# Two layers of attention, scans and experts on one core: sends in halves, scan weights requested a stage ahead, banks released singly

## What was changed

In the experts of layer 0 the rows of an item are scaled and sent in two halves, the send one step earlier (lag 2, was 3); the first item starts when two of the three weight matrices are split; the load of x is cut at 112 of 123 partitions; the bias rows are loaded after the first x. The scaled rows and the raw weights live in a room that the scans' decays use later. In the first routing the products that fold the attention's weights are issued in three parts between the routing's own. The combination fills and rounds its rows of the last slots in parts. The scans' weights and constants are requested in the stage before (`ScanLoads`: in the second routing, and in item 4 of the experts of layer 1), and are rounded and split in three groups of columns; the chain that makes the step sizes of the tokens is moved into the pipeline's sixth step, its reciprocal becomes an exponential on ScalarE. Within the scans the two banks of the decay sums and of the state's products are handed over one by one, and chunk 0 of x is projected at the early place of its step.

```diff
-                    beside.on_tensor(pe)
+                    beside.turn_on_tensor(pe)
                 pe.wait_ge(made, 4 + choices + segments)
                 for k in range(choices):
+                    if beside and k:
+                        beside.lines_on_tensor(pe)
...
+                if beside:
+                    beside.join_on_tensor(pe)
...
+        EVEN = GP // 16 * 16
...
+                    rest = row + SUB * EVEN if isinstance(row, int) else sp.snap(row + SUB * EVEN)
                     sp.wait_ge(turned.sem, turned.at(it.g - 2))
                     Carrier.carry(sp)
                     sp.wait_ge(known.sem, known.at(it.g - 2))
                     Carrier.carry(sp)
-                    sp.dma_start(x_in[it.s][0:GP], buf[bass.ds(row, GR), :].rearrange("(p t) d -> p t d", t=SUB)).then_inc(x_loaded[it.s], 16)
+                    sp.dma_start(x_in[it.s][0:EVEN], buf[bass.ds(row, SUB * EVEN), :].rearrange("(p t) d -> p t d", t=SUB)).then_inc(x_loaded[it.s], 16)
+                    sp.dma_start(x_in[it.s][EVEN:GP], buf[bass.ds(rest, GR - SUB * EVEN), :].rearrange("(p t) d -> p t d", t=SUB)).then_inc(x_loaded[it.s], 16)
+                    if first(it):
+                        sp.dma_start(rows_b[:], bias_rows.rearrange("p (e d) -> p e d", e=E0)).then_inc(consts, 16)
...
-                pipelined(sp, 5, ITEMS, UN, (0, load_x), (2, store_last), (2, free_out), (1, next_weights), (3, arrive))
+                pipelined(sp, 5, ITEMS, UN, (3, arrive), (0, load_x), (2, store_last), (2, free_out), (1, next_weights))
...
+                def split_first(n):
                     dve.wait_ge(first_high, n + 1)
                     for c, place in staged(n):
                         i = v.tensor_tensor(wt[1][0][:, n, c], place, wt[0][0][:, n, c].bitcast(F32), ALU.subtract)
                     i.then_inc(first_split, 1)
-                dve.wait_ge(first_split, 3)
-                dve.sem_inc(w_high, 3)
-                dve.wait_ge(consts, 32)
-                pipelined(dve, 5, ITEMS, UN, (2, add_bias), (1, hidden), (0, low_x), (0, know), (1, next_weights))
+                def last_of_first(it):
+                    if isinstance(it.g, int) and it.g == 0:
+                        split_first(2)
+                        dve.wait_ge(first_split, 3)
+                        dve.sem_inc(w_high, 3)
+                        dve.wait_ge(consts, 32)
+                for n in range(2):
+                    split_first(n)
+                pipelined(dve, 5, ITEMS, UN, (2, add_bias), (1, hidden), (0, low_x), (0, last_of_first), (0, know), (1, next_weights))
...
                 def send(it):
-                    pool.wait_ge(scaled.sem, scaled.at(it.g))
-                    Carrier.carry(pool)
                     pool.wait_ge(arrived.sem, arrived.at(it.g - 1))
                     Carrier.carry(pool)
-                    for t in range(SUB):
-                        pool.indirect_dma_start(res0[:, :], bass.IndirectOffsetOnAxis(ap=to_row[0:GP, it.lane % HELD, t:t + 1], axis=0),
-                                                scaled_out[it.s][0:GP, t, :], None, compute_op=ALU.add).then_inc(sent[it.s], 16)
+                    for half in range(2):
+                        pool.wait_ge(scaled.sem, scaled.at(it.g, half + 1))
+                        Carrier.carry(pool)
+                        for t in range(half * 2, half * 2 + 2):
+                            pool.indirect_dma_start(res0[:, :], bass.IndirectOffsetOnAxis(ap=to_row[0:GP, it.lane % HELD, t:t + 1], axis=0),
+                                                    scaled_out[it.s][0:GP, t, :], None, compute_op=ALU.add).then_inc(sent[it.s], 16)
...
-                pipelined(pool, 5, ITEMS, UN, (3, send), (1, hidden), (1, next_weights))
+                pipelined(pool, 5, ITEMS, UN, (2, send), (1, hidden), (1, next_weights))
...
                 def scale(it):
-                    act.wait_ge(added.sem, added.at(it.g))
                     act.wait_ge(arrived.sem, arrived.at(it.g - 2))
                     held = it.lane % HELD
-                    for t in range(SUB):
-                        i = a.activation(scaled_out[it.s][0:GP, t, :], out[it.s][0:GP, t, :], ACT.Copy, scale=weight_of[0:GP, held, t:t + 1])
-                    i.then_inc(scaled.sem, 1)
+                    for half in range(2):
+                        act.wait_ge(added.sem, added.at(it.g, half + 1))
+                        for t in range(half * 2, half * 2 + 2):
+                            i = a.activation(scaled_out[it.s][0:GP, t, :], out[it.s][0:GP, t, :], ACT.Copy, scale=weight_of[0:GP, held, t:t + 1])
+                        i.then_inc(scaled.sem, 1)
...
-                pipelined(act, 5, ITEMS, UN, (1, set_bias), (1, hidden), (0, high_x), (2, scale))
...
+                pipelined(act, 5, ITEMS, UN, (1, set_bias), (2, scale), (1, hidden), (0, high_x), (0, last_of_first))
...
+                    start_up = isinstance(it.g, int) and it.g == 0
+                    if start_up:
+                        pe.wait_ge(first_split, 1)
+                    elif j == 0:
                         pe.wait_ge(w_low, it.turn * 6 + (u * 3 + 3))
                     pe.wait_ge(x_low.sem, x_low.at(it.g))
                     for hc in range(HC):
                         pe.wait_ge(glu.sem, glu.at(it.g, hc - 1))
                         for bank, w in ((pH, fc), (pG, gt)):
+                            if start_up and hc == 0 and bank is pG:
+                                pe.wait_ge(first_split, 2)
...
+                    if isinstance(it.g, int) and it.g == 0:
+                        pe.wait_ge(first_split, 3)
...
-                p.memset(last_in[:], 0.0).then_inc(emptied, 1)
...
+                v.memset(last_in[:], 0.0).then_inc(emptied, 1)
...
+                        part = slice(0, 1) if it.g == 0 else slice(1, BATCH)
+                        v.tensor_tensor(last_r[middle, part], last_in[middle, part], last_r[middle, part].bitcast(F32), ALU.subtract).then_inc(rounded, 1)
+                        dve.wait_ge(rounded, 4 if it.g == 0 else 6)
...
+                def load_ahead(it):
+                    if isinstance(it.g, int) and it.g == 4:
+                        loads.load(sp)
...
+class ScanLoads:
+    NO = DI + CX * P
+    def __init__(self, nc, env, keep, tag, in_w, conv_cols, out_w, norm_cols, head_rows):
+        self.from_dram = in_w, conv_cols, out_w, norm_cols, head_rows
+        sb = lambda n, s: keep(f"{tag}_{n}", s)
+        self.rows, self.conv, self.norm_c = sb("rows", [P, 3, NH]), sb("conv", [P, CX, TAPS + 1]), sb("norm_c", [P, CC])
+        self.decay_all = sb("decay_all", [P, 4, NH, P])
+        flat = self.decay_all[:].rearrange("p a h t -> p (a h t)")
+        self.w_raw = flat[:, 0:KD * self.NO].rearrange("p (k e) -> p k e", k=KD)
+        self.ow_raw = flat[:, KD * self.NO:KD * self.NO + CC * D].rearrange("p (c e) -> p c e", c=CC)
+        self.rows_in, self.conv_in, self.w_in, self.z_in, self.out_in = (env.sem(f"{tag}_{n}") for n in ("rows_in", "conv_in", "w_in", "z_in", "out_in"))
+    def load(self, sp):
+        in_w, conv_cols, out_w, norm_cols, head_rows = self.from_dram
+        w = in_w.rearrange("(k p) e -> p k e", p=P)
+        sp.dma_start(self.rows[:], head_rows.rearrange("p (v h) -> p v h", h=NH)).then_inc(self.rows_in, 16)
+        sp.dma_start(self.conv[:], conv_cols.rearrange("p (c w) -> p c w", c=CX)).then_inc(self.conv_in, 16)
+        sp.dma_start(self.w_raw[:, :, DI:self.NO], w[:, :, DI:self.NO]).then_inc(self.w_in, 16)
+        sp.dma_start(self.w_raw[:, :, 0:DI], w[:, :, 0:DI]).then_inc(self.z_in, 16)
+        sp.dma_start(self.norm_c[:], norm_cols).then_inc(self.out_in, 16)
+        sp.dma_start(self.ow_raw, out_w.rearrange("(k p) e -> p k e", p=P)).then_inc(self.out_in, 16)
...
+        summed_d = Steps(sem("summed_d"), 2)
+        decayed = Steps(sem("decayed"), 2)
...
-        EARLY, LATE = ((CC,), (), (), (3,)), ((), (0,), (1,), (2,))
+        EARLY, LATE = ((CC,), (0,), (), (3,)), ((), (), (1,), (2,))
...
+        COLUMNS = slice(DI + CC * P, NO), slice(DI, DI + CC * P), slice(0, DI)
...
-                sp.dma_start(rows[:], head_rows.rearrange("p (v h) -> p v h", h=NH)).then_inc(rows_in, 16)
-                sp.dma_start(w_raw[:], in_w.rearrange("(k p) e -> p k e", p=P)).then_inc(w_in, 16)
-                sp.dma_start(conv[:], conv_cols.rearrange("p (c w) -> p c w", c=CX)).then_inc(consts_in, 16)
-                sp.dma_start(norm_c[:], norm_cols).then_inc(consts_in, 16)
-                sp.dma_start(ow_raw[:], out_w.rearrange("(k p) e -> p k e", p=P)).then_inc(consts_in, 16)
...
-                pool.wait_ge(w_high, 1)
-                p.tensor_tensor(w[1][:], w_raw[:], w[0][:].bitcast(F32), ALU.subtract).then_inc(w_low, 1)
-                pool.wait_ge(ow_high, 1)
-                p.tensor_tensor(ow[1][:], ow_n[:], ow[0][:].bitcast(F32), ALU.subtract).then_inc(ow_low, 1)
-                pool.wait_ge(prep, DA_PARTS)
```

(113 more changed lines are left out.)

116 lines of the change are left out of this document (57 added, 59 removed).

## The computation

```python
# layer 0: phase attention (f32 in, f32 out) beside top-2 experts, both on the normalised x
xn = _layernorm(x)
x = x + _L0_attn_ref(xn, ...) + _L0_ffn_ref(xn, ...)
# experts of layer 0: 8 experts, top 2, 614 rows of each sequence for each expert, 4 sequences
h = einp @ w_c_fc + b_c_fc;  g = einp @ w_gate + b_gate
o = silu(h * g) @ w_c_proj + b_c_proj        # rows weighted and summed back to their tokens
# layer 1: a forward and a backward scan (Mamba-2) beside top-1 experts
xn = _layernorm(x)
x = x + _L1_attn_ref(xn, ...) + _L1_ffn_ref(xn, ...)
# one scan:
zxbcdt = x @ in_w.T                          # z, xBC, dt
xBC = silu(dconv(xBC, conv_w, conv_b));  dt = softplus(dt + dt_bias)
S = S * exp(dt * A) + (dt * x_t) B_t;  y = S C_t + Dp * x_t
y = y * silu(z);  y = y * rsqrt(mean(y*y) + eps) * norm_w;  out = y @ out_w.T
```

## The kernel as it stood

| | |
|---|---|
| median of 3 runs | 3974.8 us (3971.89 to 3986.91) |
| profiled execution, its own time | 3985.62 us, span 3983.9 us |
| TensorE (PE) busy | 3614.1 us, 91% |
| VectorE (DVE) busy | 2437.5 us, 61% |
| GpSimd (POOL) busy | 2219.8 us, 56% |
| ScalarE (ACT) busy | 1869.3 us, 47% |
| mean granted TensorE clock | 0.948 |

### One profiled run, no edit

The page is one execution under the profiler, slowest core; times in us unless marked ns, Lnnn a source line. Parts: engine busy times, 40 slices in busy tenths (PEclk is TensorE's granted clock), DMA queues, the critical chain, the costliest instruction groups (busy, mean ns, idle before and its releaser), DMA issues. The chain is left out here.

```text
span 3983.9 us, 67746 instructions
## 1 busy us (share of the span) xinstructions
PE 3614.1 (91%) x20848; PEld 2980.9 (75%) x20848; DVE 2437.5 (61%) x4788; ACT 1869.3 (47%) x3409; POOL 2219.8 (56%) x1635
## 2 busy tenths in 40 slices
PE   8599959999999999999584999999979889999998
PEld 8367648888888888888452777777769767777776
DVE  6388844444444444443496777777755567777776
ACT  1377723333333333333244566666633465555553
POOL 2488816676666766665312555545558744544543
PEclk9799979999999999999656999999999889999999
DMA  9133321222222222221371111111147511111111
GB/s 308 44 96 105 106 92 44 43 53 53 54 52 43 50 52 52 54 33 26 106 246 55 55 57 53 54 59 55 40 126 212 179 42 56 53 55 57 55 52 34
DMA packets 297839, 304.91 MB, mean 77 GB/s; under 512 B 107592, under 2 KB 249098, under 8 KB 297476
## 3 DMA queue, kind: packets, MB, share of 16 engines
q1 hardware_dynamic: 176180, 244.16, 20.0%
q0 software_dynamic: 119808, 54.68, 7.4%
q10 hardware_dynamic: 1616, 3.15, 0.2%
HBM read 163.33 MB, written 137.89 MB: 76 GB/s over the span
## 5 line engine op out<-in xcount | busy, mean ns | idle before, releaser
L1173 POOL TENSOR_TENSOR m_ht_lo<-m_act,m_ht_hi 128x492 fp32r<-128x492 f32 x320 | 421.4, 1317 | 417.7 <-DVE m_ht_hi L1121 417.7
L1221 ACT ACTIVATE m_gate<-m_pG,m_gate_bias 128x492 f32<-128x492 f32 x320 | 214.9, 672 | 849.9 <-PE m_pG L1279 831.2
L1127 DVE SCALAR_TENSOR_TENSOR m_prod<-m_pH,m_cols,m_gate 128x492 f32<-128x492 f32 x320 | 233.6, 730 | 538.2 <-ACT m_gate L1221 421.9
L1187 POOL DMA_INDIRECT dram_res<-m_scaled,m_to_row x160 | 385.5, 2409 | 66.1 <-issue 66.1
L1296 PE MATMUL m_pO<-m_w_hi,m_ht_hi 128*123 128x256 f32 x1280 | 362.1, 283 | 2.0 <-issue 1.8
L1296 PE MATMUL m_pO<-m_w_lo,m_ht_hi 128*123 128x256 f32 x1280 | 359.7, 281 | 0.0
L1296 PE MATMUL m_pO<-m_w_hi,m_ht_lo 128*123 128x256 f32 x1280 | 359.5, 281 | 0.0
L1946 POOL TENSOR_TENSOR mb_seg_hi<-mb_da_hi,mb_upto 128x1024 fp32r<-128x1024 f32 x64 | 120.9, 1889 | 363.9 <-DVE mb_yz L2072 355.4
L1946 POOL TENSOR_TENSOR mf_seg_hi<-mf_da_hi,mf_upto 128x1024 fp32r<-128x1024 f32 x64 | 120.8, 1888 | 348.1 <-DVE mf_yz L2072 340.3
L1279 PE MATMUL m_pH<-m_xt_hi,m_w_hi 128*128 128x492 f32 x640 | 249.0, 389 | 10.9 <-issue 10.9
L1279 PE MATMUL m_pG<-m_xt_hi,m_w_hi 128*128 128x492 f32 x640 | 249.2, 389 | 0.0
(11 more groups left out here) (485 smaller groups left out, 10940.5 us busy)
## 6 DMA issues: line engine op xcount, KB each, us to landing
m_raw<-in_w_experts SPq DMA_DIRECT2D x32, 768.0 KB, 5.3
dram_buf<-zeros SPq DMA_DIRECT2D x41, 487.5 KB, 7.8
m_x_in<-dram_buf SPq DMA_DIRECT2D x40, 499.7 KB
dram_xt<-c_xt SPq DMA_DIRECT2D x32, 512.0 KB, 3.1
mf_xt<-dram_xt SPq DMA_DIRECT2D x64, 256.0 KB, 2.7
mb_xt<-dram_xt SPq DMA_DIRECT2D x64, 256.0 KB, 2.7
dram_buf<-zeros SPq DMA_DIRECT2D x32, 320.0 KB
n_x_in<-in_x SPq DMA_DIRECT2D x16, 512.0 KB, 8.6
```

What stands on the lines that cost most here:

```text
L1127: v.scalar_tensor_tensor(out=prod[hc % 2][:], in0=pH[hc % 2][:], scalar=cols[:, 0, bass.ds(e, 1), hc:hc + 1].rearrange("p o c -> p (o c)") ...
L1173: p.tensor_tensor(ht[1][:, hc, :], act_f[hc % 2][:], ht[0][:, hc, :].bitcast(F32), ALU.subtract).then_inc(h_low.sem, 1)
L1187: pool.indirect_dma_start(res0[:, :], bass.IndirectOffsetOnAxis(ap=to_row[0:GP, it.lane % HELD, t:t + 1], axis=0), scaled_out[it.s][0:GP, ...
L1221: a.activation(gate[hc % 2][:], pG[hc % 2][:], ACT.Identity, bias=gate_bias[u][:, hc:hc + 1]).then_inc(gated.sem, 1)
```

## Timing with the edit

Faster: a run takes 0.89% less time than it did.

The changed kernel takes 3943.96 us (median of four runs, 3942.14 to 3946.06) against 3979.23 us for the kernel before (four runs, 3971.89 to 3986.91): a ratio of 0.9911 (95% interval 0.9889 to 0.9934), 35 us faster. The forecast was 3917 us, so the kernel became faster as foretold, inside the range of 3885 to 3950 but near its upper end: by 35 us instead of 58.

A forecast was written before the change was run, and what follows sets the result against it. TensorE bounds the long stages (busy 91% of the span), with cheap gains at stage handovers. Terms summed to 66 us, kept as 58 since starts partly become later waits: forecast 3917 us, range 3885 to 3950.

The forecast's parts named there:

- End of the first experts and start of the combination: Layer 0 experts' handover: last item's sends a step earlier in halves, 12 us; rounding only the first batch's rows, 4 more.
- Rounding only the first batch's rows: In the combination after the first experts: rounding just these rows was to win 4 us.
- Start of the first experts: Layer 0 experts' start: two of three matrices suffice, bias rows come later, load of x cut in two; 14 us.
- Routing beside the folded weights: In the first routing, done beside the products that fold the attention's weights: 3 us.
- Starts of the scans: Weights already there, three column groups: forward scan 13 us (15 sooner, 2 back for the token-step chain), backward scan 8.
- Waits for the decays halved: Inside both scans: banks handed over singly halve TensorE's waits (16.5 us backward, similar forward), 12 us for both.
- The strongest way to the other side: Experts: GpSimd's sends before the hidden split delay TensorE 2 us in 40 items, losing 80 us; slower by over 0.5%: 0.03.

## Afterwards

### Why the prediction was right in direction and too large in size

The main cause of the measured outcome: the kernel became 35 us faster through its handovers outside the two scans. With both scans put back as they were it took 3946.3 us, against 3944.0 with all their edits. The chief parts are the experts' sends one step earlier (back at their old lag the kernel took 3962.1 us, 18 more, or 13 by the ratio to the kernel before) and x of the experts loaded in two transfers (in one transfer again it took 3958.1 us, 14 more, or 12 by the ratio). The expected gain of the scans was eaten by one of the change's own edits, the early projection of chunk 0 of x: with that alone put back to its late place the kernel took 3919.2 us, 24.8 less than the changed kernel and 27 less than with the old scans.

Point by point, by the terms that the forecast of 58 us was made of. The lead is how much earlier the trace of the changed kernel reaches the same piece of work than that of the kernel before. A scan's first steps go from its first product to its first mixing product, its even part from there to the last one; by two traces of the same scan code, an even part is uncertain by 3 to 6 us.

- **End of the first experts and start of the combination, 16 us expected: right.** Between the experts' last up product and the combination's first correction product the lead grew from 24.2 to 41.3 us, 17.1. TensorE's wait fell from 33.9 to 19.6 us, and two of the last item's four sends start before TensorE's last down product ends, as forecast. With the send at its old lag, still in halves, the wait was 34.7 us: the earlier step did it, not the halves. Rounding only the first batch's rows, priced at 4 us, cut a further wait from 6.68 to 3.90 us.
- **Start of the first experts, 14 us expected: right in size, and its reasons only in part.** The lead grew from 10.3 at the attention's last transposition to 24.9 us at the first up product. The forecast named three reasons, without weighing them: two of three matrices suffice, the bias rows come later, x is cut in two. With x in one piece and all else kept, the kernel lost 14 us, TensorE's wait for x went from 16.9 to 25.4 us, and the first down product came 13.4 us later; 2.3 us of these stood in the trace already ahead of the experts, so the cut is worth some 11 us here. It was the chief reason; what the other two are worth alone was not measured.
- **Routing beside the folded weights, 3 us expected: 8.6 measured.** VectorE stood 16.66 us for the first counts while TensorE did the folding products; with those products split and put behind the counts it stands 0.33 us. That is read from the two traces, before and after; no run isolates it:

```profile
117.92 1.53 DVE L792 TENSOR_TENSOR_SCAN r_upto_t<-r_reset,r_tot 128x64 f32<-128x64 f32 x8 [16.66 <-PE r_tot L884]
```

```profile
101.59 1.53 DVE L800 TENSOR_TENSOR_SCAN r_upto_t<-r_reset,r_tot 128x64 f32<-128x64 f32 x8 [0.33 <-PE r_tot L894]
```

- **Starts of the scans, 13 and 8 us expected: wrong.** The forward scan's first products were to start 15 us sooner, and 2 us were to be given back by the moved chain of token steps. But of TensorE's 38.1 us of waiting there only 15.4 lay inside the scan's stage (first GpSimd instruction at 2126.3, first product at 2141.7); the rest was the routing ahead of it, which VectorE does. After the change 6.7 us of the 15.4 remain, for the transfer of the scan's x. So the wait before the first product fell by 8.3 us (38.1 to 29.8), half of the 15; in the backward scan it fell by 8.5 us (18.8 to 10.3), as expected. Then the first steps took 12.1 and 10.4 us longer than before, where the forecast allowed 2 in the forward scan and nothing in the backward one: more than the whole lead of the first product was lost again. Two things made them longer. ScalarE builds the skip matrices (3.05 us) and rounds the output weights (2.8 us) on the way to TensorE's next product, which it did before while it waited for the token steps; with this work alone made earlier, in ScalarE's idle time, the forward scan's first steps took 6.5 us less. And with chunk 0 alone at its late place they took 8.4 and 5.6 us less. The two overlap, as their sum is more than was lost. TensorE also has to wait 6.6 and 8.6 us for the token steps' chain, which became little shorter (from the stage's first GpSimd instruction to its end 16.1 us instead of 19.8 in the forward scan, 17.3 instead of 19.1 in the backward one): the head start of the weights ran into it.
- **Waits for the decays halved, 12 us expected for both scans: the step that failed most clearly, as the waits went the other way.** They rose from 10.6 to 22.9 us and from 16.5 to 27.2 us, and the even parts became shorter by 5.6 and 0.8 us only. The single hand-over itself works: with chunk 0 late the even parts are 13.2 and 6.0 us shorter than before, 19.2 in sum, and with chunk 0 late but the banks in pairs again the kernel took 3941.3 us instead of 3919.2, the even parts being 11.8 and 2.3 us longer. In the forward scan that is clear of the noise, in the backward one it isn't. The forecast took a wait's price from the old order of TensorE's work, and never asked which work filled the gap ahead of that wait. It was chunk 0, and the same change moved it away.
- **The strongest way to the other side, GpSimd's sends held up by 2 us in each of 40 items: it didn't happen.** The lead at the experts' first up product is 24.9 us and at the last 24.2, so all 40 items lost 0.7 us. GpSimd's idle time before the hidden values' split fell from 417.7 to 321.5 us, and was 417.5 again with the sends at their old lag: the earlier sends were paid from that idle time.

With chunk 0 late the kernel stands 2 us from the forecast of 3917, but by luck of the signs: the even parts and the routing gave more than forecast, and the scans' starts less.

What stays open: how the remaining loss in the first steps divides between the chain of token steps, now inside the pipeline with an exponential and its table load for the reciprocal, and the rest. Putting that chain back alone was not tried, nor was the kernel with both cures, chunk 0 late and ScalarE's small work made earlier.

### What to carry to other kernels

A wait's price is worth what the rows say only as long as the order of work around it stays; when a change shortens a wait and also moves a piece of work of the waiting engine, find the gap that this piece was filling, and price the two together. An earlier start is won only if the next steps don't wait for something else: split the wait into what lies in the stage and what lies ahead of it, follow the lead past the first product, and don't move small work from an engine's idle time at the start onto its busy first steps. At a handover, look at what is issued last and at how many DMA engines carry it, and not only at the bytes.

### What the runs showed of the hardware

A load of 123 partitions is carried by few DMA engines, and what shares their queues comes late with it. In the kernel before, the last 12 us ahead of the third weight matrix's landing show (busy us of each engine, granted clock, DMA share, GB/s):

```profile
543.00:555.00 12.00, 1.90 (x8) 1.52 (x8) 2.36 (x2) 0.47 (x2) 0.00 (x0) 0.50 0.19 76
```

A share of 0.19 of 16 engines is that of three engines at work all the time, at 76 GB/s together. In the two-transfer form (112 and 11 partitions) this stretch is gone: x is there 9.4 us after its issue instead of 19.0 (18.0 in the changed kernel with x in one transfer again, where the bias rows come behind x), and the third matrix is rounded 18.8 us earlier (554.91 to 536.10; the stage itself begins 10.8 us earlier). The Trainium skill, "DMA: Bandwidth & Descriptors", section "Why a DMA increments its semaphore by 16 and not by 1", says that a transfer uses the largest number of engines up to 16 that divides the slowest dimension of both sides, which by my estimate from that rule is 3 for 123 partitions and 16 for 112. The trace agrees for the 123: 0.19 is 3 of 16.

A long wait of TensorE can also cost clock after it ends. These stretches of the changed kernel are the last of the experts of layer 1 and the start of the backward scan, with the wait of 10.3 us between them; columns as above:

```profile
3080.00:3120.00 40.00, 39.06 (x278) 36.43 (x277) 19.46 (x38) 15.42 (x34) 30.59 (x18) 1.00 0.51 154
...
3132.00:3150.00 18.00, 9.22 (x22) 5.48 (x23) 10.80 (x11) 8.61 (x16) 9.15 (x6) 0.59 0.13 45
```

TensorE works almost back to back at a granted clock of 1.00, that is 2.4 GHz, and after the wait the mean is 0.59, mostly the lower level of 1.2 GHz. Ahead of the forward scan there was no clock to lose: it was at the lower level already in the combination, where TensorE was busy for 18.5 of 20 us, and stayed there at the scan's start; in the scan's even part it is 1.00.

```profile
2020.00:2040.00 20.00, 18.54 (x75) 12.75 (x74) 18.79 (x81) 8.43 (x28) 3.48 (x5) 0.50 0.68 237
...
2093.00:2108.00 15.00, 7.72 (x13) 4.01 (x13) 8.10 (x10) 6.55 (x12) 7.69 (x4) 0.50 0.15 55
...
2300.00:2320.00 20.00, 19.31 (x117) 14.89 (x116) 14.95 (x26) 12.24 (x23) 9.12 (x10) 1.00 0.19 55
```

So a busy engine is not always at the higher level. And at the end of the first experts the shorter wait gave back only its own length: with the sends at their old lag it was 15.1 us longer, all of the combination came 14.6 us later, and the clock in the first 40 us of work behind it was 0.54 in both kernels.
